# Projection matmuls and weight row sums in another order (attention block, 8 cores)

## The chip, the cores and the metric

The kernel runs on the 8 cores of one Trainium2 chip. Each core computes one of the 8 sequences of the batch, with its own copy of the program and no exchange between the cores. The metric is the device time of one execution in microseconds, that of the slowest core.

## The reference

The layer is a "macaron": a half-weighted feed-forward step, an attention step, and the same feed-forward step again, each on the layer-normed input and added to it. The change lies in the attention step. Per core, x has 2048 tokens of 4096 features; there are 32 heads of 128 features.

```python
x = x + 0.5 * ffn(layernorm(x), A, B, Wr)
n = layernorm(x)
q = n @ Wq.T + bq;  k = n @ Wk.T + bk;  v = n @ Wv.T + bv    # split into 32 heads
scores = einsum('bhqd,bhkd->bhqk', q, k) / sqrt(128)         # causal mask
x = x + (softmax(scores) @ v) @ Wo.T + bo
x = x + 0.5 * ffn(layernorm(x), A, B, Wr)
```

The layer norm is folded into the projections. With m the mean and r the reciprocal deviation of a token, n @ W.T = r * (x @ W.T - m * rowsum(W)). So each projection needs the sum of each row of its weights, and a small correction matmul with that sum.

## The kernel before

The residual stream (4096 x 2048 in bf16) stays in SBUF as `RT`. Around line 927 the stages follow each other: feed-forward, statistics, 32 heads, output projection with statistics, feed-forward. The 32 heads are the middle of the program, and the change lies there, in `plan_head`.

For each head, `plan_head` makes two lists of steps. `proj_t` holds the three projections q, k and v. A projection has:

- 32 steps `cmm` (lines 676 to 679), one for each chunk of 128 features. Each is four matmuls of 512 tokens, into the two halves of `psA` and of `psB`. They accumulate over the 32 chunks.
- `srow` (line 686): eight matmuls with a weight of a single column of ones, which sum the weights into the upper half of `psC`.
- three short VectorE steps on one partition: a copy to `srtmp` (line 694), an add (698), and a `scalar_tensor_tensor` (708) that writes row 0 of `augsb`. Row 1 of `augsb` is the bias, loaded by DMA.
- a POOL step (704) that loads this projection's weights for the next head, once the last reader of the old ones is done.
- `augmm` (lines 719 and 721): four matmuls with only two rows (`lnrow2`, `augsb`) that close the accumulation in `psA` and `psB`.
- two VectorE steps (730), which evict `psA` and `psB` as bf16 with the scale `Rb`, about 1.2 us each.

After v come the load of the next head's bias (736), the copy of a slice of Wo to another tensor in HBM (740), 16 transposes of v into `psA` (747) and their copy to SBUF (752).

`attn_t` holds the attention of the same head. It is emitted one head later: `emit_interleaved` spreads its 160 steps evenly over the 124 steps of the next head's `proj_t`. For every block of 512 queries and every chunk of 128 keys there is a score matmul into the lower half of `psC` (762), an exponential on ScalarE (781), on the diagonal a mask on VectorE (790), a matmul of P and V into `psE0` (800), and for every second chunk two matmuls with a column of ones, which sum P into `psE1` (811). A block's tail takes the logarithm and the exponential of that sum on ScalarE (823, 826), spreads the reciprocal over 128 partitions with a matmul (830), copies it (833), multiplies `psE0` by it (837) and sends the result to HBM.

Every engine works through its steps in the order in which they were emitted, and `Plan.step` adds the semaphore waits that the tiles demand: for the last writer of what a step reads, and for the last writer and all readers of what it writes. All four matmuls of a `cmm` and both halves of an `augmm` count as one step; a reader waits for the whole step. `cmm` and `augmm` are listed as writers of `psA` and `psB`, so each `cmm` waits for the one before to have ended, and the first `cmm` of a projection waits for both evictions of the projection before.

Below, a stretch is the time from the start of the last L679 of a projection to the start of the first L676 (the first `cmm`) of the next. The stretch after q lies between q and k, the one after k between k and v, the one after v between v and the next head's q.

Of the kernel before, what the change touches and what calls it, by code (L numbers as in the profile page):

```python
# [16 lines left out]
NCH = 32  # L17
NH = 32
# [110 lines left out]
def build_nc():  # L129
# [3 lines left out]
    wqkv = nc.dram_tensor("wqkv", [NH, 3, 128, NCH, 128], F32, kind="ExternalInput").ap()  # L133
# [42 lines left out]
    psA = E_(nc.psum_tensor("psA", [128, 1024], F32))  # L176
    psB = E_(nc.psum_tensor("psB", [128, 1024], F32))
# [6 lines left out]
    p = Plan(lambda name: E_(nc.semaphore(name)))  # L184
# [4 lines left out]
    rt = B("rt")  # L189
    rtg = [B(f"rtg{i}") for i in range(8)]  # L190

    def rts_bufs(*cs):
        out = [rtg[c // 4] for c in cs]
        return out
    bA, bB = B("psA"), B("psB")
# [88 lines left out]
    RTs = lambda c, o, w: RT[:, T * c + o: T * c + o + w]  # L284
# [16 lines left out]
    for i in range(4):  # L301
# [4 lines left out]
               writes=[rt, rtg[2 * i], rtg[2 * i + 1]], dma=True, dsem=rtg[2 * i])  # L306
# [352 lines left out]
    def plan_head(h):  # L659
# [5 lines left out]
        proj_t = []  # L665
# [4 lines left out]
        ]  # L670
        for pi, (nm, wsb, bw, oT, boT, so) in enumerate(projs):
            ppar = pi % 2
            for c in range(NCH):
                def cmm(t, c=c, wsb=wsb):
                    wch = wsb[:, 128 * c:128 * (c + 1)]
                    t.matmul(psA[:, 0:512], wch, RTs(c, 0, 512), start=(c == 0), stop=False)  # L676
                    t.matmul(psA[:, 512:1024], wch, RTs(c, 512, 512), start=(c == 0), stop=False)  # L677
                    t.matmul(psB[:, 0:512], wch, RTs(c, 1024, 512), start=(c == 0), stop=False)  # L678
                    return t.matmul(psB[:, 512:1024], wch, RTs(c, 1536, 512),  # L679
                                    start=(c == 0), stop=False)  # L680
                proj_t.append(lambda c=c, cmm=cmm, bw=bw: p.step(
                    "tensor", cmm, reads=rts_bufs(c) + [rt, bw], writes=[bA, bB]))
            def srow(t, wsb=wsb):
                mm = None
                for g in range(8):
                    mm = t.matmul(psC[0:1, 512:1024], ones_c[:, :],  # L686
                                  wsb[:, 512 * g:512 * (g + 1)],
                                  start=(g == 0), stop=(g == 7))
                return mm
            proj_t.append(lambda srow=srow, bw=bw: p.step(  # L690
                "tensor", srow, reads=[bw, cstM], writes=[bChi]))
            proj_t.append(lambda: p.step(
                "vector",
                lambda v: v.tensor_copy(srtmp[0:1, 0:512], psC[0:1, 512:1024]),
                reads=[bChi], writes=[bsrt]))
            proj_t.append(lambda: p.step(
                "vector",
                lambda v: v.tensor_tensor(srtmp[0:1, 0:256], srtmp[0:1, 0:256],
                                          srtmp[0:1, 256:512], ALU.add),
                reads=[bsrt], writes=[bsrt]))  # L700
            if h + 1 < NH:
                proj_t.append(lambda pi=pi, wsb=wsb, bw=bw: p.step(
                    "gpsimd",
                    lambda g: g.dma_start(wsb, wqkv[h + 1, pi].rearrange("p c j -> p (c j)")),  # L704
                    writes=[bw], dma=True, dsem=bw))
            proj_t.append(lambda so=so: p.step(
                "vector",
                lambda v: v.scalar_tensor_tensor(augsb[par_h][0:1, so:so + 128],  # L708
                                                 srtmp[0:1, 0:128], -1.0,
                                                 srtmp[0:1, 128:256],  # L710
                                                 ALU.mult, ALU.subtract),
                reads=[bsrt], writes=[baugs[par_h]]))

            def augmm(t, so=so):
                ab = augsb[par_h]
                mm = None
                for half, ps in enumerate([psA, psB]):
                    ho = 1024 * half
                    t.matmul(ps[:, 0:512], ab[0:2, so:so + 128], lnrow2[0:2, ho:ho + 512],
                             start=False, stop=True)  # L720
                    mm = t.matmul(ps[:, 512:1024], ab[0:2, so:so + 128],
                                  lnrow2[0:2, ho + 512:ho + 1024], start=False, stop=True)
                return mm
            proj_t.append(lambda augmm=augmm: p.step(
                "tensor", augmm, reads=[baugs[par_h], bmbf], writes=[bA, bB]))
            for half, (ps, bp) in enumerate([(psA, bA), (psB, bB)]):
                ho = 1024 * half
                proj_t.append(lambda ps=ps, bp=bp, ho=ho, oT=oT, boT=boT: p.step(
                    "vector",
                    lambda v: v.tensor_tensor(oT[:, ho:ho + 1024], ps[:, :],  # L730
                                              Rb[:, ho:ho + 1024], ALU.mult),
                    reads=[bp, bRb], writes=[boT]))
        if h + 1 < NH:
# [3 lines left out]
                writes=[baugs[(h + 1) % 2]], dma=True, dsem=baugs[(h + 1) % 2]))  # L737
# [4 lines left out]
            writes=[bwohbm], dma=True, dsem=bwohbm))  # L742

        def vtr(t):
# [8 lines left out]
            reads=[bA], writes=[bvH]))  # L753
# [178 lines left out]
    if stage >= 3:  # L932
        for pi, (wsb, wb) in enumerate([(wq_sb, bwq), (wk_sb, bwk), (wv_sb, bwv)]):
            p.step("gpsimd",
                   lambda g, pi=pi, wsb=wsb: g.dma_start(
                       wsb, wqkv[0, pi].rearrange("p c j -> p (c j)")),
                   writes=[wb], dma=True, dsem=wb)
        nh = 1 if stage == 3 else NH
        prev_attn = []
        for h in range(nh):  # L940
            proj_t, attn_t = plan_head(h)
            emit_interleaved(proj_t, prev_attn)
            prev_attn = attn_t
        for f in prev_attn:
            f()
# [94 lines left out]
```

How the kernel before makes its waits and increments, by code:

```python
    def _wait(self, eng, tr, n):  # L66
        if n <= 0 or self.waited[eng].get(tr.name, 0) >= n:
            return
        self.waited[eng][tr.name] = n
        self.ops[eng].append(lambda e, h=tr, m=n: e.wait_ge(h.h, m))
# [1 line left out]
    def step(self, eng, fns, reads=(), writes=(), dma=False, dsem=None):  # L72
# [16 lines left out]
            fns = [fns]  # L89
        if dma:
            assert dsem is not None, "dma step needs dsem buf"
            tr = self.get_dsem(dsem)
        else:
            tr = self.etr[eng]
        amt = 16 if dma else 1
        tr.n += amt
        fns = list(fns)
        last = fns[-1]
        fns[-1] = lambda e, f=last, h=tr, a=amt: f(e).then_inc(h.h, a)
        self.ops[eng].extend(fns)
        cert = (tr, tr.n)
        for b in writes:
# [26 lines left out]
def build_nc():  # L129
# [814 lines left out]
        for f in prev_attn:  # L944
            f()
    if stage >= 5:
        plan_oproj()
        if dbg == 2:
            dump_rt()
    if stage >= 6:
        plan_ffn(final=True, skip_stats=True)
    for tr in p.dsems:
        p.ops["sync"].append(lambda e, h=tr, n=tr.n: e.wait_ge(h.h, n))
    block = E_(nc.Block())
    p.emit(block)
```

## Time and profile before

| | |
|---|---|
| median of 3 runs | 7230.23 us (7226.38 to 7703.28) |
| the profiled execution | 7226.38 us |
| its span, slowest core (core 7) | 7224.8 us |
| spans of the eight cores | 7198.8 to 7224.8 us |
| mean granted clock of TensorE, by core | 0.894 to 0.899 |
| PE busy, DVE busy, ACT busy | 84%, 17%, 15% of the span |
| the 32 heads | from about 578 to about 5600 us of the span |

All cores do the same work; core 7 is read here. PE's busy time is that of its matmuls. A matmul of 512 columns is shown as 0.38 us long, while those in a row start some 0.215 us apart, so the starts say more than the busy time. "Idle before" names the event that ended an engine's idle time. The granted clock is a share of full speed: 1.00 is 2.4 GHz and 0.50 is 1.2 GHz. The chain that ended last is 80% PE.

### The profile page before, as it was taken

The page shows a single profiled execution, that of the slowest core. Times are in us where ns is not written, and L with a number is a line of the kernel's source. Part 1 is how long each engine was busy: PE and PEld are TensorE (multiplying, and loading weights), DVE is VectorE, ACT ScalarE, POOL GpSimd, SP SyncE. Part 2 cuts the span into 40 slices and gives each one's busy share as a digit, 9 for nine tenths or more (in the row PEclk, how much of TensorE's full clock was granted, in tenths as well). Part 3 has the DMA queues.
Part 4 walks back from the last instruction along what each step waited for, and adds up shares of the span by engine and source line. Part 5 has one row for each costly group of instructions (what it writes and reads, how often), then busy time and mean ns, then how long its engine had stood idle before and what let it go on. Part 6 is the DMA issues. An engine that isn't in the chain of part 4 may idle for free.

```text
span 7224.8 us, 67290 instructions; the slowest of 8 cores (7198.8 to 7224.8 us)
## 1 busy us (share of the span) xinstructions
PE 6085.2 (84%) x23920; PEld 2000.2 (28%) x23920; DVE 1193.3 (17%) x2064; ACT 1098.9 (15%) x1575; POOL 241.3 (3%) x464
## 2 busy tenths in 40 slices
PE   4567888888888888989888888888899698988983
PEld 1102222222222222222222232222222132332330
DVE  3341111111111111111111111111111101111014
ACT  0000222222222222222222222222222100000000
POOL 0000000000000000000000000000000011111100
PEclk8658999999899999989999999999999699999995
DMA  6002111111111111111111111111111133333314
GB/s 100 2 1 38 30 27 33 27 33 27 38 28 30 30 27 33 27 39 28 33 28 32 28 27 39 27 33 27 33 27 21 69 128 112 110 129 117 123 45 187
DMA packets 71236, 356.08 MB, mean 49 GB/s; under 512 B 13584, under 2 KB 29968, under 8 KB 39056
## 3 DMA queue, kind: packets, MB, share of 16 engines
q0 software_dynamic: 43280, 301.44, 17.4%
q1 hardware_dynamic: 27648, 50.34, 1.9%
q8 instruction: 217, 3.56, 0.2%
q14 instruction: 91, 0.75, 0.0%
HBM read 454.94 MB, written 83.89 MB: 75 GB/s over the span
## 4 chain that ended last, share of the span: by engine, by line
PE 80%; DVE 8%; issue 6%; DMA 4%; ACT 2%; DVEq 0%; ACTq 0%; POOL 0%; SPq 0%; POOLq 0%
PE psA L676 14%; PE psB L679 10%; PE psA L677 10%; PE psB L678 10%; PE psB L902 7%; PE psA L902 7%; PE psE L811 4%; PE psE L800 4%; PE psC L762 3%; DVE BIG L730 3%; PE psC L686 2%; PE psC L329 2%; DMA RT<-xh 2%; DMA out_hbm<-BIG 1%; PE psC L331 1%
## 5 line engine op out<-in xcount | busy, mean ns | idle before, releaser
L781 ACT ACTIVATE BIG<-psC,ct 128x512 bf16<-128x512 f32 (+3 forms) x1280 | 911.2, 712 | 3665.8 <-PE psE L811 2207.7
L676 PE MATMUL psA<-RT,BIG 128*128 128x512 bf16 x3072 | 1216.4, 396 | 281.6 <-DVE BIG L730 122.7
L677 PE MATMUL psA<-RT,BIG 128*128 128x512 bf16 x3072 | 1214.2, 395 | 0.0
L678 PE MATMUL psB<-RT,BIG 128*128 128x512 bf16 x3072 | 1207.0, 393 | 0.0
L679 PE MATMUL psB<-RT,BIG 128*128 128x512 bf16 x3072 | 1201.0, 391 | 0.0
L676 PEld LDWEIGHTS psA<-RT,BIG 128*128 128x128 bf16 x3072 | 296.0, 96 | 1521.4 <-issue 1517.8
L790 DVE TENSOR_TENSOR BIG<-BIG,mpad 128x128 bf16<-128x128 bf16 (+3 forms) x512 | 165.1, 322 | 3320.7 <-ACT BIG L781 3320.5
L800 PE MATMUL psE<-BIG 128*128 128x512 bf16 x1280 | 514.5, 402 | 121.3 <-DVE augsb L708 64.8
L762 PE MATMUL psC<-BIG 128*128 128x512 bf16 (+3 forms) x1280 | 472.6, 369 | 105.8 <-ACT BIG L781 100.5
L902 PE MATMUL psA<-BIG 128*128 128x512 bf16 x2048 | 487.6, 381 | 53.0 <-DMA BIG<-wo_hbm 19.4
L902 PE MATMUL psB<-BIG 128*128 128x512 bf16 x2048 | 488.6, 381 | 38.8 <-DMA BIG<-av_hbm 10.1
L678 PEld LDWEIGHTS psB<-RT,BIG 128*128 128x128 bf16 x3072 | 307.6, 100 | 402.4 <-issue 64.0
L679 PEld LDWEIGHTS psB<-RT,BIG 128*128 128x128 bf16 x3072 | 307.4, 100 | 399.1 <-issue 59.7
L811 PE MATMUL psE<-BIG,ones_c 128*1 128x512 bf16 x1280 | 401.1, 396 | 0.0
L677 PEld LDWEIGHTS psA<-RT,BIG 128*128 128x128 bf16 x3072 | 301.5, 98 | 12.8 <-issue 0.3
L902 PEld LDWEIGHTS psA<-BIG 128*128 128x128 bf16 x2048 | 181.9, 97 | 344.5 <-issue 164.2
L902 PEld LDWEIGHTS psB<-BIG 128*128 128x128 bf16 x2048 | 182.2, 97 | 332.2 <-issue 152.5
L358 ACT ACTIVATE scr<-scr,ct 1x512 f32<-1x512 f32 x8 | 5.8, 720 | 1591.6 <-DVE scr L352 1591.6
L762 PEld LDWEIGHTS psC<-BIG 128*128 128x128 bf16 x1280 | 128.2, 100 | 396.5 <-issue 297.3
L625 PE MATMUL psA<-BIG 64*128 64x512 bf16 x64 | 37.2, 582 | 206.9 <-DVE BIG L649 111.7
L800 PEld LDWEIGHTS psE<-BIG 128*128 128x128 bf16 x1280 | 127.0, 99 | 301.7 <-issue 191.8
L704 POOL DMA_DIRECT2D BIG<-wqkv x93 | 50.2, 539 | 4789.0 <-PE psE L800 4644.6
(169 smaller groups left out, 2980.5 us busy)
## 6 DMA issues: line engine op xcount, KB each, us to landing
BIG<-wo_hbm POOLq DMA_DIRECT2D x125, 1024.0 KB, 5.1
BIG<-wqkv POOLq DMA_DIRECT2D x96, 1024.0 KB, 8.2
wo_hbm<-wo_a POOLq DMA_DIRECT2D x32, 1024.0 KB, 12.1
out_hbm<-BIG SPq DMA_DIRECT2D x64, 512.0 KB, 2.8
RT<-xh POOLq DMA_DIRECT2D x4, 4096.0 KB, 29.4
av_hbm<-BIG SPq DMA_DIRECT2D x128, 128.0 KB, 1.7
BIG<-av_hbm POOLq DMA_DIRECT2D x16, 1024.0 KB, 8.1
boj<-bo_a POOLq DMA_DIRECT2D x125, 0.2 KB, 4.7
```

What stands on the lines that cost most here:

```text
L329: t.matmul(psC[0:1, 0:512], ones_c[:, :], RTs(c, o, 512), start=(c == 0), stop=(c == nch - 1))
L676: t.matmul(psA[:, 0:512], wch, RTs(c, 0, 512), start=(c == 0), stop=False)
L677: t.matmul(psA[:, 512:1024], wch, RTs(c, 512, 512), start=(c == 0), stop=False)
L678: t.matmul(psB[:, 0:512], wch, RTs(c, 1024, 512), start=(c == 0), stop=False)
L679: return t.matmul(psB[:, 512:1024], wch, RTs(c, 1536, 512), start=(c == 0), stop=False)
L730: lambda v: v.tensor_tensor(oT[:, ho:ho + 1024], ps[:, :], Rb[:, ho:ho + 1024], ALU.mult),
L762: return t.matmul(psC[:, 0:w], kT[:, 128 * c:128 * (c + 1)], qT[:, 512 * m4 + 512 - w: 512 * (m4 + 1)], start=True, stop=True)
L781: lambda s: s.activation(Psb[par][:, rs:512], psC[:, 0:w], AF.Exp, bias=ct_eb, scale=ct_es),
L790: lambda v: v.tensor_tensor(Psb[par][:, 0:mw], Psb[par][:, 0:mw], mpad[:, 1152 - mw:1152], ALU.mult),
L800: return t.matmul(psE0[:, :], vH[:, 128 * c:128 * (c + 1)], Psb[par][:, :], start=(c == 0), stop=(c == nch - 1))
L811: mm = t.matmul(psE1[0:1, :], ones_c[:, :], Psb[cc % 2][:, :], start=(cc == 0), stop=(cc == nch - 1))
L902: mm = t.matmul(ps[:, 0:512], w[:, 128 * hh:128 * (hh + 1)], avq[:, 512 * hh:512 * (hh + 1)], start=(hh == 0), stop=False)
```

## The change

In each projection, `srow`, the copy, the add and the `scalar_tensor_tensor` are emitted ahead of the 32 `cmm` steps instead of behind them. The load of the next weights stands behind the last `cmm`, as before behind the last reader. No step is added or dropped. In the changed file, the matmuls of `cmm` are lines 701 to 704, `srow` is line 676, and the three VectorE steps are lines 684, 688 and 693.

```diff
         for pi, (nm, wsb, bw, oT, boT, so) in enumerate(projs):
             ppar = pi % 2
-            for c in range(NCH):
-                def cmm(t, c=c, wsb=wsb):
...
-                proj_t.append(lambda c=c, cmm=cmm, bw=bw: p.step(
-                    "tensor", cmm, reads=rts_bufs(c) + [rt, bw], writes=[bA, bB]))
             def srow(t, wsb=wsb):
...
                 reads=[bsrt], writes=[bsrt]))
-            if h + 1 < NH:
-                proj_t.append(lambda pi=pi, wsb=wsb, bw=bw: p.step(
-                    "gpsimd",
-                    lambda g: g.dma_start(wsb, wqkv[h + 1, pi].rearrange("p c j -> p (c j)")),
-                    writes=[bw], dma=True, dsem=bw))
             proj_t.append(lambda so=so: p.step(
                 "vector",
                 lambda v: v.scalar_tensor_tensor(augsb[par_h][0:1, so:so + 128],
...
                 reads=[bsrt], writes=[baugs[par_h]]))
+            for c in range(NCH):
+                def cmm(t, c=c, wsb=wsb):
...
+                proj_t.append(lambda c=c, cmm=cmm, bw=bw: p.step(
+                    "tensor", cmm, reads=rts_bufs(c) + [rt, bw], writes=[bA, bB]))
+            if h + 1 < NH:
+                proj_t.append(lambda pi=pi, wsb=wsb, bw=bw: p.step(
+                    "gpsimd",
+                    lambda g: g.dma_start(wsb, wqkv[h + 1, pi].rearrange("p c j -> p (c j)")),
+                    writes=[bw], dma=True, dsem=bw))
```

TensorE between k and v, before: the rows stand between the last `cmm` of k (L679) and the first of v (L676). L686 is `srow`, L719 and L721 are `augmm`, the others belong to attention.

```order
L686 MATMUL psC<-BIG,ones_c 1x512 x8
L762 MATMUL psC<-BIG 128x128
L800 MATMUL psE<-BIG 128x512 x2
L811 MATMUL psE<-BIG,ones_c 1x512 x2
L762 MATMUL psC<-BIG 128x512
L719 MATMUL psA<-lnrow,augsb 128x512
L721 MATMUL psA<-lnrow,augsb 128x512
L719 MATMUL psB<-lnrow,augsb 128x512
L721 MATMUL psB<-lnrow,augsb 128x512
L830 MATMUL psE<-nrec,ones_b 128x512
L762 MATMUL psC<-BIG 128x512
L800 MATMUL psE<-BIG 128x512
```

The same place after the change; L676 is now `srow`, that of v. Ahead of these rows stand one L800 and two L811, and the first `cmm` of v (L701) follows them.

```order
L762 MATMUL psC<-BIG 128x512
L719 MATMUL psA<-lnrow,augsb 128x512
L721 MATMUL psA<-lnrow,augsb 128x512
L719 MATMUL psB<-lnrow,augsb 128x512
L721 MATMUL psB<-lnrow,augsb 128x512
L830 MATMUL psE<-nrec,ones_b 128x512
L762 MATMUL psC<-BIG 128x512
L800 MATMUL psE<-BIG 128x512
L676 MATMUL psC<-BIG,ones_c 1x512 x8
L762 MATMUL psC<-BIG 128x512
L800 MATMUL psE<-BIG 128x512
L811 MATMUL psE<-BIG,ones_c 1x512 x2
```

`srow` moved from ahead of `augmm` to behind it and behind the tail of an attention block (L830, L762, L800). What attention stands in the stretch has moved on by about four steps.

TensorE from the transposes of v (L747) to the next head's first `cmm`, before:

```order
L747 MATMUL psA<-ident,BIG 128x128 x16
L800 MATMUL psE<-BIG 128x512
L811 MATMUL psE<-BIG,ones_c 1x512 x2
L830 MATMUL psE<-nrec,ones_b 128x512
L676 MATMUL psA<-RT,BIG 128x512
```

The same place after the change, where the first `cmm` is L701:

```order
L747 MATMUL psA<-ident,BIG 128x128 x16
L800 MATMUL psE<-BIG 128x512
L811 MATMUL psE<-BIG,ones_c 1x512 x2
L830 MATMUL psE<-nrec,ones_b 128x512
L676 MATMUL psC<-BIG,ones_c 1x512 x8
L762 MATMUL psC<-BIG 128x512
L762 MATMUL psC<-BIG 128x384
L800 MATMUL psE<-BIG 128x512
L701 MATMUL psA<-RT,BIG 128x512
```

`srow` of the next head's q and the first steps of an attention now stand between the tail and the first `cmm`.

VectorE at the same place after the change, from the copy of the transposed v (L752) on. Before, L790 followed on L837; L684, L688 and L693 came some 32 `cmm` later, as L694, L698 and L708.

```order
L752 COPY BIG<-psA 128x2048
L833 CAST rbsb<-psE 128x512
L837 TENSOR_TENSOR BIG<-psE,rbsb 128x512
L684 COPY srtmp<-psC 1x512
L688 TENSOR_TENSOR srtmp<-srtmp 1x256
L790 TENSOR_TENSOR BIG<-BIG,mpad 128x128
L693 SCALAR_TENSOR_TENSOR augsb<-srtmp 1x128
L790 TENSOR_TENSOR BIG<-BIG,mpad 128x256
```

L693, which writes the row of `augsb` next to the bias, has moved to soon after the bias load of its head was issued, and a mask (L790) stands behind it.

## Rows read from the trace of the kernel before

**Rows 1.** Groups by line, whole span: busy, mean ns, idle before and its releasers.

```profile
L676 PE MATMUL psA<-RT,BIG 128*128 128x512 bf16 x3072 | 1216.4, 396 | 281.6 <-DVE BIG L730 122.7 <-DMA BIG<-wqkv 10.5 <-DVE BIG L752 1.5
L800 PE MATMUL psE<-BIG 128*128 128x512 bf16 x1280 | 514.5, 402 | 121.3 <-DVE augsb L708 64.8 <-DVE BIG L837 42.3 <-DVE BIG L790 13.7
```

**Rows 2.** Timeline, stretch after k in one head: start us, length us, engine, instruction.

```profile
3018.75 0.38 PE L679 MATMUL psB<-RT,BIG 128*128 128x512 bf16 x1
3019.06 1.89 PE L686 MATMUL psC<-BIG,ones_c 128*1 128x512 bf16 x8
...
3023.15 0.59 PE L811 MATMUL psE<-BIG,ones_c 128*1 128x512 bf16 x2
...
3024.52 0.72 ACT L826 ACTIVATE nrec<-scr,ct 1x512 bf16<-1x512 f32 x1
...
3025.49 0.37 PE L830 MATMUL psE<-nrec,ones_b 1*128 1x512 bf16 x1 [0.46 <-ACT nrec L826]
3025.97 0.69 DVE L833 CAST rbsb<-psE 128x512 bf16<-128x512 f32 x1 [3.18 <-PE psE L830]
...
3026.04 0.38 PE L762 MATMUL psC<-BIG 128*128 128x512 bf16 x1 [0.18 <-ACT BIG L781]
...
3026.83 0.69 DVE L837 TENSOR_TENSOR BIG<-psE,rbsb 128x512 bf16<-128x512 f32 x1 [0.17 <-DVE rbsb L833]
3027.44 1.22 DVE L730 TENSOR_TENSOR BIG<-psA,Rb 128x1024 bf16<-128x1024 f32 x1
...
3027.67 0.59 PE L800 MATMUL psE<-BIG 128*128 128x512 bf16 x1 [1.25 <-DVE BIG L837]
3028.76 1.23 DVE L730 TENSOR_TENSOR BIG<-psB,Rb 128x1024 bf16<-128x1024 f32 x1
...
3030.13 0.59 PE L676 MATMUL psA<-RT,BIG 128*128 128x512 bf16 x1 [1.87 <-DVE BIG L730]
```

**Rows 3.** Timeline, stretch after q of the same head.

```profile
2968.43 0.38 PE L679 MATMUL psB<-RT,BIG 128*128 128x512 bf16 x1
...
2973.26 0.38 PE L719 MATMUL psA<-lnrow,augsb 2*128 2x512 bf16 x1
...
2974.40 1.23 DVE L730 TENSOR_TENSOR BIG<-psA,Rb 128x1024 bf16<-128x1024 f32 x1 [0.67 <-PE psB L721]
...
2977.10 0.59 PE L676 MATMUL psA<-RT,BIG 128*128 128x512 bf16 x1 [1.96 <-DVE BIG L730]
```

**Rows 4.** Timeline, stretch after v, up to the next head's q.

```profile
3071.28 0.38 PE L679 MATMUL psB<-RT,BIG 128*128 128x512 bf16 x1
...
3073.41 0.34 PE L762 MATMUL psC<-BIG 128*128 128x384 bf16 x1
...
3075.23 0.38 PE L800 MATMUL psE<-BIG 128*128 128x512 bf16 x1 [0.25 <-DVE augsb L708]
...
3075.54 0.38 PE L719 MATMUL psA<-lnrow,augsb 2*128 2x512 bf16 x1
...
3084.58 0.58 PE L830 MATMUL psE<-nrec,ones_b 1*128 1x512 bf16 x1 [1.75 <-ACT nrec L826]
3085.09 0.61 PE L676 MATMUL psA<-RT,BIG 128*128 128x512 bf16 x1
```

**Rows 5.** Busy time by stretch: us, engines' busy us (instructions), PEclk, DMA share, GB/s.

```profile
2975.30:2982.00 6.70, 4.90 (x12) 1.39 (x13) 1.81 (x3) 2.02 (x3) 0.00 (x0) 0.50 0.43 90
3026.50:3033.30 6.80, 3.61 (x8) 0.97 (x9) 3.21 (x4) 0.78 (x1) 0.00 (x0) 0.50 0.34 77
3077.70:3087.90 10.20, 7.41 (x29) 3.11 (x30) 4.59 (x7) 2.16 (x5) 0.00 (x0) 0.50 0.82 175
```

**Rows 6.** Timeline, head 0, stretch after q (no attention beside it).

```profile
621.08 0.37 PE L719 MATMUL psA<-lnrow,augsb 2*128 2x512 bf16 x1 [2.11 <-DVE augsb L708]
...
624.90 0.59 PE L676 MATMUL psA<-RT,BIG 128*128 128x512 bf16 x1 [2.81 <-DVE BIG L730]
```

**Rows 7.** Line 736, the bias load: issue to landing.

```profile
DMA to landing us min/median/max: 7.4/7.8/10.1
```

More of the change, by code:

```diff
@@ L672, in plan_head @@
             ppar = pi % 2
-            for c in range(NCH):
-                def cmm(t, c=c, wsb=wsb):
[L675 to L680, printed above, removed]
-                proj_t.append(lambda c=c, cmm=cmm, bw=bw: p.step(
-                    "tensor", cmm, reads=rts_bufs(c) + [rt, bw], writes=[bA, bB]))
             def srow(t, wsb=wsb):
@@ L712, in plan_head @@
                 reads=[bsrt], writes=[baugs[par_h]]))
+            for c in range(NCH):
+                def cmm(t, c=c, wsb=wsb):
+                    wch = wsb[:, 128 * c:128 * (c + 1)]
+                    t.matmul(psA[:, 0:512], wch, RTs(c, 0, 512), start=(c == 0), stop=False)
+                    t.matmul(psA[:, 512:1024], wch, RTs(c, 512, 512), start=(c == 0), stop=False)
+                    t.matmul(psB[:, 0:512], wch, RTs(c, 1024, 512), start=(c == 0), stop=False)
+                    return t.matmul(psB[:, 512:1024], wch, RTs(c, 1536, 512),
+                                    start=(c == 0), stop=False)
+                proj_t.append(lambda c=c, cmm=cmm, bw=bw: p.step(
[5 more added lines that the diff above has]
+                    writes=[bw], dma=True, dsem=bw))
             def augmm(t, so=so):
```

## Prediction

> **What bounds the kernel now.** I read the page first: PE is 84% busy and makes 80% of the chain that ended last, no other engine is over 17%. So time is won only where PE stands still or runs at the lower clock, and I asked the groups by line what ends its idle time. Two groups answer [rows 1]. The first `cmm` of a projection (L676) waits 122.7 us in all for the evictions on VectorE (L730). The matmul of P and V (L800) waits 64.8 us for L708, the last of the three short steps behind `srow`. The reader is to see that both lie at the end of a projection. So I went to the timeline of one head and followed its three stretches there, from the last L679 to the next first L676:
>
> - after q, 2968.43 to 2977.10: 8.7 us [rows 3];
> - after k, 3018.75 to 3030.13: 11.4 us [rows 2];
> - after v, 3071.28 to 3085.09: 13.8 us [rows 4].
>
> In the stretch after k, PE streams some 20 matmuls at 0.22 us, 4.4 us of 11.4. What does the rest is one line of waits: `srow`, the VectorE steps, `augmm`, the evictions, the next `cmm`. Last I read the granted clock around them: it is 0.50, the 1.2 GHz level, over 6.7, 6.8 and 10.2 us [rows 5], and 1.00 in between. The low clock reaches 4.9, 3.2 and 2.8 us into the dense `cmm` that follow (from 2977.1, 3030.1 and 3085.1). There the matmuls take twice as long, the gaps between steps stay, so a little under half is lost: I take 2.3, 1.4 and 1.3 us.
>
> **The change, stretch by stretch.** Nothing is added or dropped: the 768 `srow` matmuls and 288 short VectorE steps of 96 projections stay. What changes is what waits for what. `augmm` no longer waits for the short steps, since these ran 32 `cmm` earlier; and `srow` of the next projection stands where PE waited for the evictions. I write each stretch anew from its last L679 (time 0) with the distances of the rows.
>
> After k. The order is L800, two L811, L762, `augmm`, L830, L762, L800, `srow`, L762, L800, two L811, `cmm`. L811 starts at 0.5, `augmm` at 1.35. From L811 to L826 it was 1.37 us (3023.15 to 3024.52), to L830 another 0.97, to L833 0.48, to L837 0.86 [rows 2]: so L830 at 2.85, L833 at 3.35, L837 at 4.2. From L837 to the L800 that waits for `psE0` it was 0.84 (3027.67): 5.05. The next L762 waits for an exponential, 1.52 after L826 (3026.04), long done. Then `srow` at 5.35 for 1.8 us (eight in 1.89 with a last one of 0.38, so starts 0.215 apart [rows 2]), L762 at 7.2, L800 at 7.4, L811 at 7.7, first `cmm` at 8.2. The evictions are hidden: the first starts 0.61 behind L837, the second 1.32 later, and 1.37 behind that the `cmm` may start, 7.5. So the stretch falls from 11.4 to 8.2 at full clock. What is late next is L837, through L800.
>
> After q. L762 at 0.2, L800, `augmm` at 0.6; the eviction starts 1.14 behind `augmm` (2973.26 to 2974.40) [rows 3], at 1.7. From a score matmul through exponential and mask to its L800 it was 1.82 us (3073.41 to 3075.23) [rows 4], through a VectorE queue busy with the short steps; here that queue is empty, I take 1.6: L800 at 1.8, L811 at 2.1. `srow` starts at 2.65 instead of idle time, L762 follows at 4.5, L830 at 4.8. L833 comes at 5.4, behind the copy of `srow`'s result, L837 at 6.3, its L800 at 7.1, `cmm` at 7.4; both evictions ended by 4.3. So 8.7 becomes 7.4.
>
> After v. `augmm` at 0.6. From it to L830 it was 9.04 us (3075.54 to 3084.58) [rows 4]: evictions, transposes, sums and the tail, all of which stay. So L830 at 9.65 and `srow` 0.5 later; where the first `cmm` of the next head started at once, it now waits for `srow`, and then for a score matmul, an exponential and a mask, 1.9 us to L800. With the low clock ending as before 12.4 us behind `augmm` (3087.9), `srow` ends at 13.3, L800 comes at 15.2, `cmm` at 15.5. At full clock the transposes and sums take some 1.1 us less and `srow` 1.8: 12.8. So this stretch, 13.8 now, gets longer unless the clock rises.
>
> The clock. I know no price for the clock in the new order. After q, PE is dense for the first 5 us and idle for 2 of the last 2.5; before, it stood still 2 us and lost 2.3 after. Ends: 0 and 2.3. I take 0.8. After k, 1.3 us of idle lie ahead of `srow` and the low clock would fall on `srow`; ends 0 and 2.4 (1.8 for `srow`, the rest behind it); I take 1.6, near the 1.4 of now. After v, ends 12.8 and 16.9 (the 15.5 and another fall of 1.4 behind it, since PE idles anew ahead of the first `cmm`); I take 15.2, near the row.
>
> The middles of the projections hold the same attention, four steps later; I cost them at nothing.
>
> The sum, per head: after q (8.7 + 2.3) - (7.4 + 0.8) = 2.8; after k (11.4 + 1.4) - (8.2 + 1.6) = 3.0; after v (13.8 + 1.3) - 15.2 = -0.1. Together 5.7 us, over the 31 heads that have an attention beside them 177 us. Head 0 has waits of 2.11 and 2.81 us in a stretch [rows 6]. The first goes, of the second 1.8 are filled by `srow`, in two stretches 7.8 us; its first `srow` now stands ahead of the first `cmm`, -2.8: 5. So 182 us off the profiled execution's 7226.4 us, which is 4 us under the median of the runs: 7044 us.
>
> **Does the new wait bite?** L693 writes `augsb` beside the bias, and for q of the next head it waits for that bias load, which POOL issues about 1.2 us into the stretch after v (it follows the weight load that waits for the last `cmm`). Behind L693 on VectorE stand a mask and all that follows, and PE waits for that mask at the third `cmm`. The load landed in 7.4 to 10.1 us [rows 7], so by 8.6 to 11.3. VectorE reaches L693 at 12 (full clock) to 15. So it costs nothing, with 1 to 6 us to spare. The load carries 0.8 KB and lands late because POOL issued a 1 MB weight load half a microsecond ahead. The Trainium skill (DMA: Bandwidth & Descriptors, Anatomy of one DMA) fits about 2 us fixed plus bytes over bandwidth to one DMA; by it this load would be in by some 3 us and the wait out of the question, but the trace has 7.8 in the median, so the trace decides and the wait stays a rival.
>
> **Rivals.**
>
> 1. The clock stays up: PE's idle time in the stretches falls by about half, and no low clock follows. Per head 3.6 + 4.6 + 2.3 = 10.5 us: 326 + 5, so 6896 us. For it: the clock was 1.00 wherever PE was dense. Against: after q, less than 2 us of idle were enough, and the stretch after v keeps its transposes and its tail. The Trainium skill (TensorE: Matmul & The Clock Gate, HAM oscillation) has the same picture: waits between groups of matmuls drop the clock in every round, and work put together keeps it up. By that rule this case is right if the waits left are short enough; the trace does not show how short.
> 2. Other waits take the place of the old: the low clock keeps its cost and falls on `srow` too, and the stretch after v has the new wait in full. After q the `cmm` phase loses 1.6, after k 2.2, after v 16.9: 2.0 + 2.4 - 1.8 = 2.6 us per head: 7140 us. For it: all three stretches still end in a wait for L837 or a mask.
> 3. Slower: the bias load is late. L693 is passed only after the landing; with the 3 us until PE asks for the mask, each microsecond of landing beyond some 17 costs one, 31 times, and the 5.7 gained are gone at a landing time near 22 us from issue. At 30 us the time would be 7226 + 31 x 7.3 - 5 = 7447 us. For it: it shares the queue with two transfers of 1 MB. Against: 31 landings, none above 10.1.
> 4. The moved steps do not shorten anything, because the tail of an attention block ends the stretch anyway: 7226. Against it: PE's waits of rows 1 name VectorE's short steps and evictions.
>
> **How the numbers follow.** A measurement of this kernel tells about 2% (145 us) from no change, that is 7086 here. Forecast 0.62, alone 6985 to 7105, a sixth of it above 7086. Rival 1: 0.14. Rival 2: 0.19. Rival 3: 0.03. Rival 4: 0.02. Faster 0.52 + 0.14 = 0.66; within 0.10 + 0.19 + 0.02 = 0.31; slower 0.03. The range of 6970 to 7120 holds the forecast, a third of rival 1 and the better half of rival 2.
>
> **What would show it.** In the changed profile L719 has no idle time ended by L693, and L701 (the first `cmm`) none worth naming ended by L730. The stretch after k is 8 to 10 us and that after q 7 to 8.5; the one after v is no shorter than 13. L800 waits more for L837 than the 42 us of now. The clock still falls to 0.50 in at least two stretches of a head. The prediction is wrong if the stretch after v is under 12.5 or over 17 us, if L790 waits for a DMA, or if the clock no longer falls after k.

## The result and the profile after

The changed kernel takes 0.9693 of the time of the kernel before (95% interval 0.968 to 0.9706): 3.1% faster, some 222 us. Its comparable runs lie between 6995.0 and 7016.5 us; runs in which half of the chip was held at a lower clock are left out, for both kernels. On another chip, later, the ratio was 0.9699 (0.9631 to 0.9766). The forecast of 7044 us was 28 to 49 us too slow, inside its range.

The profiled execution took 7016.45 us against 7226.38, so 209.9 us less. Its slowest core is core 4, with a span of 7014.9 us; the cores lie between 6977.5 and 7014.9 us, their mean granted clock between 0.913 and 0.919 (0.894 to 0.899 before). PE is busy for 86% of the span.

The groups by line of the changed kernel (busy, mean ns, idle before and its releasers) answer to [rows 1]:

```profile
L701 PE MATMUL psA<-RT,BIG 128*128 128x512 bf16 x3072 | 1166.7, 380 | 160.2 <-PE psB L704 37.3 <-DVE BIG L730 2.0
L800 PE MATMUL psE<-BIG 128*128 128x512 bf16 x1280 | 514.8, 402 | 87.1 <-DVE BIG L837 63.8 <-DVE BIG L790 16.3 <-PE psB L721 6.1
L719 PE MATMUL psA<-lnrow,augsb 2*128 2x512 bf16 x96 | 36.9, 384 | 0.5 <-PE psB L704 0.2
L676 PE MATMUL psC<-BIG,ones_c 128*1 128x512 bf16 x768 | 261.4, 502 | 10.4 <-DMA BIG<-wqkv 10.4
```

The two waits that the change aimed at are gone: the first `cmm` waits 2.0 us for L730 where it waited 122.7, and nothing waits for the third short step at `augmm` any more (64.8 us at L800 before). A part came back at the next name in the line, as foreseen: L800 waits 63.8 us for L837 where it waited 42.3. The last row says something else as well. `srow` is 768 matmuls, as before, but its mean is now 502 ns. Before, it was this (groups by line of the kernel before):

```profile
L686 PE MATMUL psC<-BIG,ones_c 128*1 128x512 bf16 x768 | 181.2, 379 | 0.0
```

379 ns is the length at full clock. So the low clock now falls on `srow` in many heads, where it used to fall on `cmm`.

The timeline of the changed kernel shows the three stretches of one head. After q (answers to [rows 3]), core 4: start us, length us, engine, instruction.

```profile
2712.97 0.38 PE L704 MATMUL psB<-RT,BIG 128*128 128x512 bf16 x1
...
2713.55 0.39 PE L719 MATMUL psA<-lnrow,augsb 2*128 2x512 bf16 x1
...
2714.69 1.23 DVE L730 TENSOR_TENSOR BIG<-psA,Rb 128x1024 bf16<-128x1024 f32 x1
...
2715.53 1.89 PE L676 MATMUL psC<-BIG,ones_c 128*1 128x512 bf16 x8
...
2719.87 0.38 PE L800 MATMUL psE<-BIG 128*128 128x512 bf16 x1 [0.67 <-DVE BIG L837]
2720.08 0.38 PE L701 MATMUL psA<-RT,BIG 128*128 128x512 bf16 x1
```

`augmm` starts 0.58 us behind the last `cmm` instead of 4.83, `srow` runs while VectorE evicts, and the stretch is 7.1 us long (forecast 7.4, before 8.7). After k and after v (answer to [rows 2] and [rows 4]), the same head:

```profile
2759.36 0.38 PE L704 MATMUL psB<-RT,BIG 128*128 128x512 bf16 x1
...
2763.56 0.69 DVE L837 TENSOR_TENSOR BIG<-psE,rbsb 128x512 bf16<-128x512 f32 x1 [0.17 <-DVE rbsb L833]
...
2764.40 0.59 PE L800 MATMUL psE<-BIG 128*128 128x512 bf16 x1 [1.25 <-DVE BIG L837]
...
2764.91 2.96 PE L676 MATMUL psC<-BIG,ones_c 128*1 128x512 bf16 x8
...
2768.87 0.39 PE L701 MATMUL psA<-RT,BIG 128*128 128x512 bf16 x1
...
2808.21 0.38 PE L704 MATMUL psB<-RT,BIG 128*128 128x512 bf16 x1
...
2817.89 0.58 PE L830 MATMUL psE<-nrec,ones_b 1*128 1x512 bf16 x1 [1.75 <-ACT nrec L826]
2818.40 3.52 PE L676 MATMUL psC<-BIG,ones_c 128*1 128x512 bf16 x8
...
2823.86 0.38 PE L701 MATMUL psA<-RT,BIG 128*128 128x512 bf16 x1
```

After k, L837 starts 4.20 us behind the last `cmm`, where the forecast had 4.2; then `srow` takes 2.96 us instead of 1.89, since the clock is low. After v the eight matmuls take 3.52 us, nearly twice the full-clock time, and they stand where the first `cmm` used to start at once.

The busy times by stretch of the same head (us, busy us of each engine with its instructions, PEclk, DMA share, GB/s) take turns: stretch after q, middle, stretch after k, middle, stretch after v, middle. A "middle" is here the time from the first `cmm` of a projection to its last. The third and the fifth row answer to [rows 5].

```profile
2713.00:2720.10 7.10, 5.46 (x24) 1.74 (x23) 5.22 (x7) 3.30 (x5) 0.56 (x1) 1.00 0.70 125
2720.10:2759.40 39.30, 37.45 (x159) 12.82 (x158) 1.58 (x5) 7.15 (x11) 0.00 (x0) 1.00 0.04 9
2759.40:2768.90 9.50, 7.61 (x26) 1.86 (x25) 4.55 (x6) 2.74 (x4) 0.53 (x1) 0.82 0.66 124
2768.90:2808.20 39.30, 38.10 (x160) 13.10 (x160) 1.07 (x4) 9.22 (x12) 0.00 (x0) 1.00 0.00 0
2808.20:2823.90 15.70, 11.16 (x44) 3.89 (x43) 7.16 (x11) 3.21 (x6) 1.52 (x3) 0.67 0.72 143
2823.90:2863.00 39.10, 37.26 (x157) 12.41 (x156) 3.33 (x8) 7.89 (x12) 0.00 (x0) 1.00 0.01 4
```

The reader is to look at the third number from the right. All three middles have 1.00. In the kernel before, the middles of k and v of one head had this:

```profile
2977.10:3018.70 41.60, 40.20 (x159) 13.46 (x160) 2.26 (x5) 8.23 (x11) 0.00 (x0) 0.94 0.04 9
3030.10:3071.30 41.20, 40.02 (x162) 13.32 (x162) 0.00 (x0) 8.28 (x11) 0.00 (x0) 0.96 0.00 1
```

Almost the same work took 41.6 and 41.2 us against 39.3 (the middle of v has 160 matmuls where it had 162, about 0.4 us of the difference, as e7 shows below). That is where most of the time came from. The table has the means over the 31 heads behind head 0 (30 where the next head is needed), each worked out from the starts of the first and last `cmm` on the timeline of the profiled core. The period is the distance from one head to the next; the six columns add up to it, within 0.1.

| us | after q | after k | after v | middle q | middle k | middle v | period |
|---|---|---|---|---|---|---|---|
| before | 8.7 | 11.4 | 13.8 | 40.7 | 41.5 | 41.4 | 157.5 |
| changed | 7.1 | 9.9 | 15.1 | 39.6 | 39.4 | 39.4 | 150.4 |

Of the 7.1 us per head, the stretches give 1.8 (1.6 + 1.5 - 1.3) and the middles, in which nothing was edited, give 5.3 (1.1 + 2.1 + 2.0). The edit took waits out of the stretches, but most of its pay is the clock behind them; the experiments test this.

Over the program: up to the first `cmm` of the last head's v the profiled core gained 230.0 us (5552.45 to 5322.43), that is 31 x 7.1 and some 10 us of head 0 and the ends. Some 20 us went again in the part behind the heads, which the change does not touch: there the statistics' matmuls were busy for 60.8 and 63.8 us (L329, L331) against 50.6 and 51.3 before. This belongs to the core that was read: from the last `cmm` to the end the eight cores took 1622 to 1653 us, core 4 longest and at the lowest granted clock there (0.867), against 1625 to 1641 before. Why core 4 had the low clock more often was not tested.

### The profile page after: what moved, and what is told of

It reads as the page before. It is cut to its first block, busy times and chain, and to the rows that moved or that the text cites. A ratio compares the mean times of both kernels' runs of the same rounds, so it can differ in the third digit from the quotient of the medians.

```text
span 7014.9 us, 67133 instructions; the slowest of 8 cores (6977.5 to 7014.9 us)
## 1 busy us (share of the span) xinstructions
PE 6007.7 (86%) x23920; PEld 1977.1 (28%) x23920; DVE 1200.0 (17%) x2064; ACT 1098.9 (16%) x1575; POOL 241.3 (3%) x464
## 4 chain that ended last, share of the span: by engine, by line
PE 82%; issue 6%; DVE 5%; DMA 4%; ACT 2%; DVEq 0%; ACTq 0%; POOL 0%; POOLq 0%; SPq 0%
PE psA L701 14%; PE psB L704 10%; PE psA L702 9%; PE psB L703 9%; PE psA L902 7%; PE psB L902 7%; PE psE L811 5%; PE psE L800 4%; PE psC L762 4%; PE psC L676 4%; PE psC L329 2%; DMA RT<-xh 2%; PE psC L331 1%; DMA out_hbm<-BIG 1%; DVE BIG L730 1%
## 5 line engine op out<-in xcount | busy, mean ns | idle before, releaser
L701 PE MATMUL psA<-RT,BIG 128*128 128x512 bf16 x3072 | 1166.7, 380 | 160.2 <-PE psB L704 37.3
L704 PE MATMUL psB<-RT,BIG 128*128 128x512 bf16 x3072 | 1164.2, 379 | 0.0
L703 PE MATMUL psB<-RT,BIG 128*128 128x512 bf16 x3072 | 1163.5, 379 | 0.0
L702 PE MATMUL psA<-RT,BIG 128*128 128x512 bf16 x3072 | 1163.2, 379 | 0.0
L790 DVE TENSOR_TENSOR BIG<-BIG,mpad 128x128 bf16<-128x128 bf16 (+3 forms) x512 | 166.3, 325 | 3300.7 <-ACT BIG L781 3299.2
L701 PEld LDWEIGHTS psA<-RT,BIG 128*128 128x128 bf16 x3072 | 293.3, 95 | 1332.3 <-issue 1327.6
L800 PE MATMUL psE<-BIG 128*128 128x512 bf16 x1280 | 514.8, 402 | 87.1 <-DVE BIG L837 63.8
L762 PE MATMUL psC<-BIG 128*128 128x512 bf16 (+3 forms) x1280 | 456.7, 357 | 117.6 <-ACT BIG L781 111.4
L811 PE MATMUL psE<-BIG,ones_c 128*1 128x512 bf16 x1280 | 401.4, 396 | 0.0
L704 PEld LDWEIGHTS psB<-RT,BIG 128*128 128x128 bf16 x3072 | 297.3, 97 | 368.1 <-issue 3.7
L703 PEld LDWEIGHTS psB<-RT,BIG 128*128 128x128 bf16 x3072 | 295.9, 96 | 368.4 <-issue 4.1
L676 PE MATMUL psC<-BIG,ones_c 128*1 128x512 bf16 x768 | 261.4, 502 | 10.4 <-DMA BIG<-wqkv 10.4
L762 PEld LDWEIGHTS psC<-BIG 128*128 128x128 bf16 x1280 | 124.2, 97 | 416.7 <-issue 313.3
```

The lines of the kernel that those rows point to most:

```text
L676: mm = t.matmul(psC[0:1, 512:1024], ones_c[:, :], wsb[:, 512 * g:512 * (g + 1)], start=(g == 0), stop=(g == 7))
L704: return t.matmul(psB[:, 512:1024], wch, RTs(c, 1536, 512), start=(c == 0), stop=False)
L762: return t.matmul(psC[:, 0:w], kT[:, 128 * c:128 * (c + 1)], qT[:, 512 * m4 + 512 - w: 512 * (m4 + 1)], start=True, stop=True)
L790: lambda v: v.tensor_tensor(Psb[par][:, 0:mw], Psb[par][:, 0:mw], mpad[:, 1152 - mw:1152], ALU.mult),
L800: return t.matmul(psE0[:, :], vH[:, 128 * c:128 * (c + 1)], Psb[par][:, :], start=(c == 0), stop=(c == nch - 1))
L811: mm = t.matmul(psE1[0:1, :], ones_c[:, :], Psb[cc % 2][:, :], start=(cc == 0), stop=(cc == nch - 1))
```

## The experiments

The theory after this reading: the change pays through the clock, since waits of PE in a stretch drop the clock of the `cmm` behind it. The rival: it pays by the waits that it takes off the chain themselves, and the clock only follows the length. Some experiments also ask which half of the change counts: `srow` in the place of the wait for the evictions, or the short steps off the path of `augmm`. The means of every experiment, as in the table above, on the slowest core of its profile. In the traces of e1, e6 and e7 some matmul records are missing (1 to 6% of a `cmm` line); where the first of a projection is, its start is put 0.215 us ahead of the second's.

| us | after q | after k | after v | middle q | middle k | middle v | period |
|---|---|---|---|---|---|---|---|
| e1_spread | 4.4 | 7.5 | 9.6 | 43.5 | 44.1 | 44.5 | 153.6 |
| e2_chain_late | 7.6 | 11.1 | 15.7 | 39.2 | 39.4 | 39.9 | 152.9 |
| e3_fill | 7.1 | 8.3 | 12.3 | 39.4 | 40.1 | 39.3 | 146.6 |
| e4_q_spread | 7.1 | 10.6 | 9.9 | 42.5 | 40.4 | 39.4 | 150.0 |
| e5_q_spread_fill | 7.3 | 8.3 | 8.5 | 42.1 | 39.3 | 39.4 | 144.7 |
| e6_before_fill | 9.8 | 12.2 | 13.2 | 39.1 | 39.4 | 39.8 | 153.6 |
| e7_before_fill_less | 9.2 | 11.6 | 12.7 | 39.1 | 39.4 | 39.8 | 151.7 |

### e1_spread: the short steps off the path, `srow` not in the wait

The four steps go inside the projection, between its `cmm`.

```diff
+            gpos = [8, 11, 13, 15]
             for c in range(NCH):
...
+                for gi, gc in enumerate(gpos):
+                    if gc == c:
+                        proj_t.append(grp[gi])
                 proj_t.append(lambda c=c, cmm=cmm, bw=bw: p.step(
```

> srow and its three short VectorE steps stand inside each projection (ahead of cmm 8, 11, 13, 15), so augmm still waits for nothing, but nothing fills the wait for the evictions. Theory (two separate gains, the wait of augmm and the filled wait for the evictions, and a clock that falls where PE stands still): stretches after q, k, v of about 4.4, 7.5 and 10.5 us, srow costs 1.6 us per projection in the dense middle, and the clock falls after all three, costing 1 to 2 us each: per head within -2.5 and +0.5 us of the changed kernel, 6930 to 7020 us. Rival (filling the wait for the evictions with srow is nearly all of the gain): most of the gain is lost, 7100 us or more.

Measured: 7093.6 to 7115.3 us, ratio 0.9816 (0.9774 to 0.9859), slower than the changed kernel. The theory's time (6930 to 7020 us) was missed by 74 us or more; the time is about the rival's 7100, though 3.9 of the 7.1 us per head are left. The stretches got as short as the theory of waits wants: together 21.5 us against 32.1. The middles got 13.7 us longer (132.1 against 118.4). What `srow` and the attention steps that come into the middle with it cost at full clock is read from e5 below, which has them in q alone: 42.1 us at clock 1.00 against 39.4. Three times 2.7 are 8.1 of the 13.7; the other 5.6 are the clock. The busy times by stretch of this kernel (columns as above): the 8 us behind the stretch after q, the stretch after k, and the 8 us behind that.

```profile
2916.40:2924.40 8.00, 7.95 (x28) 2.75 (x30) 1.38 (x2) 1.55 (x2) 0.00 (x0) 0.81 0.48 105
2960.70:2968.20 7.50, 3.27 (x13) 0.89 (x13) 3.74 (x4) 2.74 (x4) 0.53 (x1) 0.93 0.76 132
2968.20:2976.20 8.00, 7.70 (x21) 2.19 (x22) 0.00 (x0) 0.78 (x1) 0.00 (x0) 0.64 0.09 24
```

The stretch after k is nearly all at the high clock, 0.93, and PE works 3.27 us of its 7.5; the `cmm` behind it pay with 0.64. The x21 of that row against x28 of the first says the same, roughly, since records are missing: fewer matmuls in 8 us. A shorter stretch with emptier time is worth no more than a longer one that is filled. The theory of waits alone is out.

### e2_chain_late: `srow` in the wait, the short steps at the end

`srow` stays ahead of the `cmm`; the copy now also reads `psA`, so that it waits for the last `cmm` and `augmm` waits for the short steps, as before the change.

```diff
+            proj_t.append(lambda: p.step(
+                "vector",
+                lambda v: v.tensor_copy(srtmp[0:1, 0:512], psC[0:1, 512:1024]),
+                reads=[bChi, bA], writes=[bsrt]))
...
```

> srow stays ahead of the cmm, as in the changed kernel, but the copy of its result waits for the last cmm (it reads psA's tile too), so augmm waits for the three VectorE steps again. Theory: augmm starts some 1.7 us later after q and after v, 0.5 to 1 us later after k, where the tail of the attention block binds: 4 us per head over the changed kernel, about 7130 us (7090 to 7180). Rival (the filled wait is nearly all of the gain): 7005 to 7040 us.

Measured: 7079.8 to 7091.6 us, ratio 0.9795 (0.9767 to 0.9824), at and just under the lower end of the first expectation. The period is 2.5 us above the changed kernel's, where 4 was expected. The timeline of this kernel, stretch after q; L685 to L688 are `cmm` here:

```profile
3041.86 0.38 PE L688 MATMUL psB<-RT,BIG 128*128 128x512 bf16 x1
...
3042.34 0.68 DVE L694 COPY srtmp<-psC 1x512 f32<-1x512 f32 x1 [3.42 <-PE psB L688]
...
3044.01 0.27 DVE L708 SCALAR_TENSOR_TENSOR augsb<-srtmp 1x128 bf16<-1x128 f32 x1
...
3044.66 0.39 PE L719 MATMUL psA<-lnrow,augsb 2*128 2x512 bf16 x1
...
3046.37 3.22 PE L676 MATMUL psC<-BIG,ones_c 128*1 128x512 bf16 x8
...
3049.52 0.61 PE L762 MATMUL psC<-BIG 128*128 128x512 bf16 x1
3049.93 0.51 PE L685 MATMUL psA<-RT,BIG 128*128 128x512 bf16 x1
...
3051.02 0.39 PE L830 MATMUL psE<-nrec,ones_b 1*128 1x512 bf16 x1
```

`augmm` starts 2.80 us behind the last `cmm`, against 0.58, yet the stretch after q grows by 0.5 us only and those after k and v by 1.2 and 0.6. The rows show one reason: in the changed kernel the end of the stretch after q was L830 and the L800 that waits for L837, and here L830 comes at 3051.02, behind the first `cmm`. With the short steps emitted later, the attention beside them has moved on as well, so this edit does more than to bring the old wait back. With that reserve: of 7.1 us per head, `srow` in the place of the wait gives 4.6 without the other half, and the other half adds 2.5 to it. Alone the other half gave 3.9 (e1), with `srow` moved too, but to a place where it fills no wait.

### e3_fill: the changed kernel with the idle time filled

Matmuls whose result nobody reads (identity by 512 columns of `RT`, into the upper half of `psC`) stand where PE waits in the stretches after k and v: work is added, none left out.

```diff
+        def fill(n):
+            def ff(t):
+                mm = None
+                for i in range(n):
+                    mm = t.matmul(psC[:, 512:1024], ident[:, :], RTs(i, 0, 512),
+                                  start=True, stop=True)
+                return mm
+            p.step("tensor", ff, reads=[cstD, rt] + rts_bufs(0, 4, 8), writes=[bChi])
...
+                if m4 == 2:
+                    fill(2)
+                if m4 == 3:
+                    fill(8)
                 p.step("tensor",
                        lambda t: t.matmul(psE1[:, :], ones_b[0:1, 0:128], nrec[0:1, 0:512],
```

Besides these two places (ahead of L830) there are 3 ahead of the transposes, 3 ahead of the last score matmul of the fourth query block, and 5 and 2 ahead of its first and its fifteenth P and V matmul.

> The changed kernel plus matmuls whose result nobody reads (identity by x into the free half of psC), put where PE waits in the stretches after k (2 + 5) and after v (3 + 2 + 3 + 8). Theory (the low clock after k and v is due to PE standing still there, and costs 1.5 us after k and 2.5 after v): the clock stays at 1.00, stretches of about 8.3 and 13 us, 3 to 4 us per head, 6880 to 6920 us. Rival (the stretches are bound by waits on VectorE and ScalarE, and the clock costs little): no change or slower, 7005 to 7060 us.

Measured: 6862.5 to 6891.2 us, ratio 0.9488 (0.9447 to 0.9529), at and under the lower end of the expectation. 23 added matmuls per head, and the head is 3.8 us shorter. Busy times by stretch of this kernel: stretch after q, the 8 us behind it, stretch after k, stretch after v.

```profile
2970.40:2977.50 7.10, 5.46 (x23) 1.75 (x22) 5.21 (x7) 3.25 (x5) 0.56 (x1) 1.00 0.72 126
2977.50:2985.50 8.00, 7.85 (x28) 2.70 (x27) 0.28 (x1) 0.92 (x3) 0.00 (x0) 0.79 0.16 38
3018.30:3026.50 8.20, 7.85 (x32) 2.23 (x30) 4.47 (x6) 2.75 (x4) 0.53 (x1) 1.00 0.74 136
3065.90:3078.20 12.30, 11.16 (x60) 4.08 (x59) 7.16 (x11) 3.21 (x6) 1.52 (x3) 1.00 0.87 171
```

After k and v the clock is 1.00, and the stretches have the length that the forecast gave them at full clock: 8.2 (forecast 8.2) and 12.3 (forecast 12.8). The clock is the cause, not a companion. The second row is odd: behind the stretch after q, which this experiment does not touch, the clock now falls in 17 of 31 heads (more below).

### e4_q_spread and e5_q_spread_fill: shorter still, without and with filling

e4 puts the four steps of q alone inside the projection, so that `srow` of q no longer lengthens the stretch after v. e5 adds the matmuls of e3 and 2 and 4 more in the stretch after q.

```diff
+            gpos = [8, 11, 13, 15] if pi == 0 else [0, 0, 0, 0]
```

> As the changed kernel for k and v; for q the srow group stands inside the projection, as in e1_spread. Theory (srow of q and the first steps of attention behind it lengthen the stretch after v by about 5 us): the stretch after v falls from 15.1 to 10.2 us plus up to 1.3 us of low clock in the middle of q, srow costs 1.6 there: 2 to 3.3 us per head under the changed kernel, 6900 to 6945 us. Rival (the low clock and the waits behind the tail only move into the middle of q): 6990 to 7020 us.

> e4_q_spread (srow of q inside q, those of k and v ahead) with the unread matmuls of e3_fill after k and v, and 2 + 4 of them in the stretch after q. Theory (e4 gained little over the changed kernel only because the clock fell in the middle of q, in half of the stretches after q, and after k): stretches of 7.1, 8.3 and 8.5 to 10 us at full clock, middles of 41.2, 39.3 and 39.3: 144 to 145 us per head, 6770 to 6830 us. Rival (the clock falls for another reason than PE standing still in the stretches): as e3_fill or e4_q_spread, 6850 to 6980 us.

Measured: e4 6980.9 to 6982.9 us, ratio 0.965 (0.9622 to 0.9678), missed by some 35 us and 8 us short of the rival's 6990. The stretch after v fell by 5.2 us, `srow` and the attention steps that came back with it into the middle of q cost 2.7 there (by e5, as above), and the clock took another 1.9: 0.2 in the middle of q, 1.0 behind the stretch after q and 0.7 after k. e5 6819.6 to 6843.2 us, at and above the upper end of the expectation (6830). On its chip, as on those of e8 and e10 below, one of the two kernels has a single run to compare, so it has no interval; the ratio is about 0.943 (6831 by 7243). Busy times by stretch of e4: the stretches after k and after v.

```profile
3043.70:3054.40 10.70, 8.88 (x25) 1.90 (x24) 5.02 (x7) 2.75 (x4) 0.53 (x1) 0.68 0.57 110
3093.70:3103.70 10.00, 6.34 (x32) 2.68 (x30) 4.23 (x5) 2.33 (x4) 1.52 (x3) 0.83 0.80 157
```

The same view of e5: the stretches after q, k and v, and the whole middle of q behind the last.

```profile
2915.90:2923.10 7.20, 6.69 (x29) 2.26 (x28) 5.22 (x7) 3.33 (x5) 0.56 (x1) 1.00 0.72 127
2962.40:2970.70 8.30, 7.95 (x33) 2.29 (x32) 4.55 (x6) 2.75 (x4) 0.53 (x1) 1.00 0.73 138
3010.00:3018.50 8.50, 8.45 (x48) 3.18 (x46) 4.23 (x5) 2.33 (x4) 1.52 (x3) 1.00 0.95 174
3018.50:3060.50 42.00, 39.70 (x168) 13.60 (x168) 6.13 (x14) 8.80 (x13) 0.00 (x0) 1.00 0.13 21
```

With the clock at 1.00 in all of them, the move that was worth 0.4 us per head in e4 (150.4 to 150.0) is worth 1.9 with its 6 matmuls over e3 (146.6 to 144.7). Some 1.1 of this are the move (the stretch after v 3.8 shorter, the middle of q 2.7 longer); the rest is the middle of k, 0.8 shorter, since the 6 matmuls hold the clock behind the stretch after q. This is the best version found.

### e6_before_fill and e7_before_fill_less: the order of before, filled

If the clock is most of it, the kernel before must gain by filling alone. e6 puts 4 unread matmuls ahead of every `augmm`, 8 ahead of the first `cmm` of k and of v, and those of e3. e7 keeps 2 ahead of `augmm` of q, 5 and 4 ahead of the first `cmm` of k and v, and those of e3. The diff is a part of that of e7.

```diff
-                proj_t.append(lambda c=c, cmm=cmm, bw=bw: p.step(
-                    "tensor", cmm, reads=rts_bufs(c) + [rt, bw], writes=[bA, bB]))
+                proj_t.append(lambda c=c, cmm=cmm, bw=bw, pi=pi: (
+                    fill(6 - pi) if c == 0 and pi > 0 else None, p.step(
+                    "tensor", cmm, reads=rts_bufs(c) + [rt, bw], writes=[bA, bB])))
```

> The kernel before, in its own order, with unread matmuls where PE waits: 4 ahead of augmm, 8 ahead of the first cmm of k and v, and those of e3_fill. Theory (the change won about half by removed waits and half by the clock, 2.2, 2.1 and 1.2 us behind the stretches): the waits stay, 8.5, 11 and 13 us, but the middles shorten to 39.4: 150 to 153 us per head, 7000 to 7085 us, close to the changed kernel without any of its reordering. Rival (the gain is that of the order alone, and the clock only follows it): 7190 us or more.

> e6_before_fill with fewer unread matmuls: 2 instead of 4 ahead of augmm and for q alone, 5 and 4 instead of 8 ahead of the first cmm of k and v. Theory (in e6 the clock was up, and only the surplus of unread matmuls lengthened the stretch after q by 2.2 us and that after k by 0.9): stretches of about 9.2, 11.4 and 13 us with the middles of e6 (39.1, 38.3, 39.8): 151 us per head, 7010 to 7060 us. Rival (fewer of them no longer hold the clock up): 7100 us or more.

Measured: e6 7106.4 to 7111.6 us, missed: the middles are 39.1 to 39.8 us, so the clock is up, but there were too many matmuls: the stretch after q is 9.8 us where it was 8.7, that after k 12.2 where it was 11.4. (The expectation of e7 took 2.2 and 38.3 from e6, read where first `cmm` records are missing; they are 1.1 and 39.4.) e7 7055.0 to 7058.1 us, ratio 0.9751 (0.9709 to 0.9792), as expected, at the upper end. Busy times by stretch of e7: stretch after q, middle of k, stretch after k, middle of v.

```profile
3039.20:3048.30 9.10, 7.18 (x30) 2.08 (x29) 4.52 (x7) 2.33 (x4) 0.56 (x1) 1.00 0.56 99
3048.30:3087.70 39.40, 37.26 (x156) 13.01 (x160) 2.26 (x5) 8.23 (x11) 0.00 (x0) 1.00 0.03 7
3087.70:3099.30 11.60, 9.68 (x34) 2.77 (x33) 5.37 (x8) 3.21 (x5) 0.53 (x1) 0.85 0.55 103
3099.30:3139.00 39.70, 38.28 (x158) 13.08 (x162) 0.00 (x0) 8.21 (x11) 0.00 (x0) 1.00 0.00 0
```

The middles are about those of the changed kernel, 39.4 and 39.7 at clock 1.00, with the old order and the old waits, whose stretches hardly changed (9.2, 11.6, 12.7). So the clock alone is worth 5.8 us per head (157.5 to 151.7), where the change gave 7.1. The waits are worth something too: with the clock held in both orders, the new one is 5.1 us shorter than the old (e3 146.6, e7 151.7). The change got 7.1 of the 10.9 that both give together.

### e8_best_again, e9_changed_again, e10_best_third: repeats

e8 and e10 are the kernel of e5 on two more chips, e9 is the changed kernel on the chip of e7 and e8.

> e5_q_spread_fill again, for an interval: 6820 to 6840 us as in its first runs, 5.4 to 5.8% under the kernel before.

> The changed kernel on the same chip as e7 and e8: 6995 to 7016 us, as in its earlier runs. Theory of e7: within 0.7% of it.

> e5_q_spread_fill a third time, only for an interval: 6820 to 6840 us, 5.4 to 5.8% under the kernel before.

Measured: e8 6826.6 and e10 6824.4 us, one run each, as expected; e9 7004.5 to 7042.3 us, ratio 0.9699 (0.9631 to 0.9766), two of three runs in the expected range and the third 26 us above it. The best version is some 180 us under the changed kernel on the one chip where both ran (e8 and e9).

## Why the prediction was too small, and what it had right

**The direction and the mechanism** were right. Both waits of [rows 1] went, L837 through L800 came next, and the stretches walked at full clock were confirmed within half a microsecond where the clock stayed up: 7.4 forecast and 7.1 measured after q, 8.2 and 8.3 after k (e3), 12.8 and 12.3 after v (e3). Of the 5.7 us per head that were forecast, 4.2 lay in the clock behind the stretches (2.3 - 0.8 + 1.4 + 1.3); of the 7.1 measured, 5.3 lie in the middles.

**After q, 2.8 us per head: too small.** The failed step is "Ends: 0 and 2.3. I take 0.8" for the clock. The middle of k behind that stretch is 39.4 us at 1.00, as long as in e7, where the clock was held: the cost was the end 0. That is 0.8 of the 1.4 us per head by which the sum fell short. The walk was another 0.3 too long. The gain was 8.7 + 2.1 - 7.1 = 3.7.

**After k, 3.0 us: right.** The clock's cost in the new order was 1.6 taken and 1.7 found (9.9 against 8.2), and it falls on `srow`, as said. What the old order lost behind the stretch is best read from e7, which has that order with the clock up: its middle of v is 39.8 us where the kernel before has 41.4, so 1.6 was lost and 1.4 taken. The gain was 11.4 + 1.6 - 9.9 = 3.1. Read in this way, the losses behind the three stretches were 2.1, 1.6 and 1.6, where "a little under half" of the low clock gave 2.3, 1.4 and 1.3: a fair estimate, so the failed term is the price of the clock in the new order after q.

**After v, -0.1: right.** 15.2 was forecast, 15.1 came; the old loss of 1.3 is the 40.7 of the middle of q against 39.1 in e7, that is 1.6, and the new middle of q still has 0.2 of low clock. The gain was about 0.

**The middles, costed at nothing,** gave 0.1 or 0.2 us besides the clock. The attention moved by four steps takes two matmuls out of the middle of v (39.4 against 39.8 at full clock) and puts one into that of q (39.4 against 39.1).

**The sum** was 177 us over 31 heads and is 220. Head 0 was put at 5 and gave, with the ends of the stage, some 10. That the program gained only 210 in the profiled run, and not 230, is the 20 us behind the heads.

**The rivals.** Rival 1 (the clock stays up, 6896 us) did not happen to the change, since the clock still falls after k and v, 0.82 and 0.67 in the windows; but e3, in which it was made to happen for the most part, ran at 6863 to 6891 us. The Trainium skill (TensorE: Matmul & The Clock Gate, HAM oscillation) says that idle time between groups of matmuls drops the clock again and again. The traces agree: 0.64 behind a stretch with waits in e1, and 1.00 behind filled ones in e3 (after k and v) and e7. Rival 2 (the low clock keeps its cost everywhere, 7140 us) was right after k, on `srow`, and wrong after q and after v (16.9 against 15.1 and the 0.2 behind it). Rival 3 (the bias load is late) fell: the load lands in 8.9 us in the median and 11.2 at most, and L693 never waited for it. The views of the load (L736) and of L693 show the landing, the waits and who waited:

```profile
DMA to landing us min/median/max: 7.4/8.9/11.2
```

```profile
its engine sat idle before it (us, times) until:
  DVE srtmp L688: 0.2, 1
who waited for it (us, times):
  ACT BIG L781: 14.3, 23
```

The 14.3 us are waits of ScalarE, which is not the bottleneck. Rival 4 (nothing gets shorter) is out.

**The marks set beforehand.** L719 without a wait for L693, L701 with 2.0 us for L730, 9.9 us after k, 7.1 after q, 15.1 after v, more than 42 us of L800 for L837 (63.8): all came. The low clock is in two stretches of a head.

## What to carry to other kernels

Read the cost of a wait of TensorE in the dense work behind it too: the same 32 `cmm` with their attention (the middle of k in the old order) took 41.5 us behind a stretch with waits and 39.4 behind the same stretch with the waits filled (e7). Work that has to be done anyhow (here `srow`) is best put into the wait; taking it out to shorten the stretch gave less (e1), and where no such work is at hand, a few matmuls that nobody reads paid for themselves (e3, e5, e7), as long as they fit into the wait (e6 had too many). Judge a move with the clock held as well as without: that of e4 was worth 0.4 us per head without and about 1.1 with it.

## What was not expected of the hardware

The stretch after q is the same in the changed kernel, e3 and e4: 7.1 us, PE busy for 5.46 us, clock 1.00 throughout. Behind it the clock stays at 1.00 in all but one of 31 heads of the changed kernel, but falls in 17 of 31 in e3 (0.79 over the next 8 us, as shown) and in 22 of 31 in e4. So what decides lies not in the stretch alone; the head ahead of it and its period differ between the three, and no run separated these. Nor does the program alone decide: in the same execution of e3, with the same work, it is 13 heads on core 0 and 18 on core 7. It stays open. e5, with 6 more matmuls in that stretch (6.69 us busy), no longer shows the fall: its middle of k is 39.3 us.
